# Causal attention beside a quantized FFN on eight cores: two weight blocks multiplied in f32, low halves on VectorE, FFN sums begun from x

## The edit

Blocks 0 and 1 of both weights are multiplied as they arrive, in f32, with one product instead of three; the other six are split as before. Every block has its own place in memory, so no load waits for a place. All low halves are made by VectorE, none by GpSimd. The column sums are spread over VectorE's list (CB's before the tiles, RB's between them), and ScalarE makes the statistics of four token tiles. ACC begins each chunk with x (and, for the last two chunks, with x plus the normalized x and, on even tiles, the bias), loaded into it, so the late additions of x and of the normalized x (hx, x0add) are gone; for the two chunks that the FFN handles first the normalized x is added in ht, half of it now by VectorE. The core of the diff:

```diff
+        def n_mm(t, ec, a, b):
+            kt, hf = divmod(t, 2)
+            ks, qs = slice(kt * 128, kt * 128 + 128), slice(hf * CW, hf * CW + CW)
+            w.wait_ge(d_w[ec], 32)
+            if ec < 2:
+                return tensor.matmul(PB[MBANK[t]][:], WF[1][ec][:, ks], WF[0][ec][:, qs],
+                                     start=(ec == 0), stop=False)
+            w.wait_ge(a_wq, ec - 1)
+            w.wait_ge(a_wk, ec - 1)
+            if (a, b) != (0, 0):
+                w.wait_ge(v_wl, 2 * (ec - 2) + a + 1)
+            return tensor.matmul(PB[MBANK[t]][:], WKT[a][:, ec - 2, ks], WQT[b][:, ec - 2, qs],
+                                 start=False, stop=(ec == ND - 1 and (a, b) == (1, 0)))
+        def pairs(ec):
+            return PAIRS if ec >= 2 else PAIRS[:1]
...
-        for ec in range(ND):
-            for t in range(7):
-                i = n_tile(t, [ec])
-                if ec == ND - 1:
-                    i.then_inc(p_n, 1)
...
+        for ec in range(ND - 1):
+            for a, b in pairs(ec):
+                for t in range(7):
+                    n_mm(t, ec, a, b)
+            if ec >= 5:
+                w.wait_ge(a_row, ec - 5)
+                row(3, ec - 5, PB[7]).then_inc(p_row, 1)
+        for t in range(7):
+            for a, b in PAIRS:
+                i = n_mm(t, ND - 1, a, b)
+            i.then_inc(p_n, 1)
...
         def w_lo(ec):
...
+            w.wait_ge(a_wq, ec - 1)
+            vector.tensor_tensor(WQT[1][:, ec - 2, :], WS[0][ec - 2][:], WQT[0][:, ec - 2, :],
+                                 ALU.subtract).then_inc(v_wl, 1)
+            w.wait_ge(a_wk, ec - 1)
+            vector.tensor_tensor(WKT[1][:, ec - 2, :], WS[1][ec - 2][:], WKT[0][:, ec - 2, :],
+                                 ALU.subtract).then_inc(v_wl, 1)
...
         def f2(n):
...
-            if k == 0:
-                w.wait_ge(d_acc[g], 16 * ci)
-                w.wait_ge(v_xu, ND)
-                w.wait_ge(p_f, n + 1)
-                vector.tensor_scalar(ACC[:, g, :], PB[ffn_bank(n)][:], sc, B2[:, g:g + 1], ALU.mult,
-                                     ALU.add).then_inc(v_f2, 1)
+            if K == 0:
+                w.wait_ge(v_xu, g + 1)
+            elif k == 0:
+                w.wait_ge(d_acc[g], 32 * ci)
...
         def ht(u):
+            f = HFR[(u - ND) % 5]
+            w.wait_ge(d_hf[(u - ND) % 5], 16 * ((u - ND) // 5 + 1))
+            w.wait_ge(d_hx[u % 2], 16 * ((u - 16) // 2 + 1))
+            gpsimd.tensor_tensor(f[:], f[:], HXR[u % 2][:], ALU.add).then_inc(g_ht, 1)
...
-        def x0add(dt):
-            w.wait_ge(g_hx, n_hx(dt) + 1)
-            w.wait_ge(g_oz, done["oz"])
-            w.wait_ge(g_acc, done["acc"])
-            gpsimd.tensor_tensor(ACC[:, dt, :], ACC[:, dt, :], HRR[1][:], ALU.add).then_inc(g_x0, 1)
-            done["x0"] += 1
...
+        def accld(i):
+            ci, dt = divmod(i, ND)
+            w.wait_ge(d_acc[dt], 32 * ci + 16)
+            if ci == 0:
+                src = xT_h[dt, :, 2 * CW:3 * CW]
+            else:
+                w.wait_ge(d_res[dt % 2], 64 * (ci + 2))
+                src = hX_h[2 - ci, dt]
+            sync.dma_start(out=ACC[:, dt, :], in_=src).then_inc(d_acc[dt], 16)
...
+        w_load(0)
         sync.dma_start(out=CST[:], in_=cst_h).then_inc(d_cst, 16)
+        w_load(1)
+        w_load(2)
+        xnat(0)
+        xnat(1)
+        w_load(3)
+        xnat(2)
+        xnat(3)
+        for ec in range(4, ND):
+            w_load(ec)
```

More of the change, by code:

```diff
@@ L220, in timetable @@
         extra += [(t, "xu", p), (t + 0.1, "xn", p), (t + 0.2, "col", p)]
+        if p >= 16 and p % 2 == 0:
+            extra.append((t + 0.3, "res", p))
     for q, (kind, a, b) in enumerate(GROUPS):
@@ L251, in timetable @@
         pool.append((t + 2, "hs", p))
-        sp.append((t + 1.5, "xnst", p))
         pool.append((t + 4.5, "xl", p))
-        t = max(t + 8, at["col", p] + 1.5)
+        r = t
+        if p < 16:
+            sp.append((t - 0.5, "xnst", p))
+        else:
+            if p % 2 == 0:
+                r = at["res", p]
+            else:
+                r = t + 5.8
+                pool.append((r, "res", p))
+            sp.append((r + 2, "rst", p))
+        t = max(t + 8, at["col", p] + 1.5, r + 1.5)
         act.append((t, "hh", p))
@@ L395, in build_nc @@
     W_AT = [R_AT[0], R_AT[1], R_AT[2], BB_AT]
-    WQT = [sb(f"WQT{i}", W_AT[i], [128, ND, D], BF16) for i in range(2)]
-    WKT = [sb(f"WKT{i}", W_AT[2 + i], [128, ND, D], BF16) for i in range(2)]
-    WST = [sb(f"WST{i}", (R_AT[4] if i < 4 else MW_AT) + 4096 * i, [128, D], F32) for i in range(8)]
+    WF = [[sb(f"WF{b}{e}", W_AT[2 * b + e], [128, D], F32) for e in range(2)] for b in range(2)]
+    WQT = [sb(f"WQT{i}", W_AT[i] + 4096, [128, ND - 2, D], BF16) for i in range(2)]
+    WKT = [sb(f"WKT{i}", W_AT[2 + i] + 4096, [128, ND - 2, D], BF16) for i in range(2)]
+    WS_AT = [[R_AT[4] + 4096 * i for i in range(4)] + [WQ_AT, WQ_AT + 4096],
+             [H_AT + 4096 * i for i in range(4)] + [MW_AT + 24576, MW_AT + 28672]]
+    WS = [[sb(f"WS{b}{i}", WS_AT[b][i], [128, D], F32) for i in range(ND - 2)] for b in range(2)]
+    WST = [sb(f"WST{i}", R_AT[4] + 4096 * i, [128, D], F32) for i in range(4)]
     QST = [[sb(f"QST{a}{i}", R_AT[4] + 8192 * a + 4096 * i, [128, D], I32) for i in range(2)]
@@ L404, in build_nc @@
     XNAT = [sb(f"XNAT{i}", XN_AT[i], [128, D], F32) for i in range(16)]
-    ACQ = [sb(f"ACQ{i}", H_AT + 4096 * i, [128, D], F32) for i in range(2)]
     G_AT = [R_AT[4], R_AT[0], R_AT[0], ST_AT]
-    XT_AT = [[G_AT[c] + 2048 * (i % 2) if c < 3 else ACC_AT + 2048 * i for i in range(ND)] for c in range(4)]
-    XT = [[sb(f"XT{c}{i}", XT_AT[c][i], [128, CW], F32) for i in range(ND)] for c in range(4)]
+    ACC = sb("ACC", ACC_AT, [128, ND, CW], F32)
+    XT = [[sb(f"XT{c}{i}", G_AT[c] + 2048 * i, [128, CW], F32) for i in range(2)] * 4 for c in range(3)]
+    XT.append([ACC[:, i, :] for i in range(ND)])
     XN = [[sb(f"XN{c}{i}", G_AT[c] + 4096 + 2048 * i, [128, CW], F32) for i in range(2)] for c in range(4)]
@@ L422, in build_nc @@
     BVB = sb("BVB", ST_AT + 4096, [128, D], F32)
-    HRR = [sb(f"HRR{i}", ST_AT + 8192 + 2048 * i, [128, CW], F32) for i in range(2)]
-    HFR = [sb(f"HFR{i}", ST_AT + 2048 * i, [128, CW], F32) for i in range(3)]
+    HFR = [sb(f"HFR{i}", ST_AT + 2048 * i, [128, CW], F32) for i in range(5)]
     YP = [sb(f"YP{i}", YP_AT + 2048 * i, [128, CW], F32) for i in range(2)]
@@ L470, in build_nc @@
     GMX = small("GMX", [1, 1])
+    AST = small("AST", [128, 3])
     NEGM = small("NEGM", [128, 1])
@@ L552, in att_bank, with n_bn @@
         return NFB + q % NAB
-    MBANK = [0, 1, 2, 3, 4, 5, 6, 0, 1, 2, 3, 4, 5, 6, 0, 7]
-    MFREE = [0, 0, 0, 0, 0, 0, 0, 1, 2, 3, 4, 5, 6, 7, 8, 0]
+    def n_bn(u):
+        return 2 * u + 2 if u < 4 else 2 * u - 6
+    MBANK = [0, 1, 2, 3, 4, 5, 6, 0, 1, 2, 3, 4, 5, 6, 7, 5]
+    MFREE = [0, 0, 0, 0, 0, 0, 0, 1, 2, 3, 4, 5, 6, 7, 0, 13]
+    MLAST = [7, 8, 9, 10, 11, 15, 13, 14]
     def n_row(c, r):
@@ L562, in prog_pe, with bias_col @@
         w = Waits(tensor)
-        def n_tile(t, ecs):
+        def n_mm(t, ec, a, b):
             kt, hf = divmod(t, 2)
[L566 to L579, removed]
+            ks, qs = slice(kt * 128, kt * 128 + 128), slice(hf * CW, hf * CW + CW)
[11 more added lines that the diff above has]
+            return PAIRS if ec >= 2 else PAIRS[:1]
+        def bias_col(b):
+            for i8 in range(ND):
+                i = tensor.matmul(PB[7][:, b * 8 + i8:b * 8 + i8 + 1], ACQ[b][:, i8 * 128:i8 * 128 + 128],
+                                  ONES[:, 0:1], start=True, stop=True)
+            i.then_inc(p_rc, 1)
         def row(c, r, ps):
@@ L585, in row @@
             return tensor.matmul(ps[:], ONES[:], ROWS[c][:, r, :], start=True, stop=True)
-        for ec in range(ND):
-            for t in range(7):
-                i = n_tile(t, [ec])
-                if ec == ND - 1:
-                    i.then_inc(p_n, 1)
[L592 to L602, removed]
-        for t in range(7, 16):
-            if t == 15:
-                w.wait_ge(a_rc, 1)
+        for ec in range(ND - 1):
[9 more added lines that the diff above has]
+            i.then_inc(p_n, 1)
+        w.wait_ge(a_row, 2)
+        row(3, 2, PB[7]).then_inc(p_row, 1)
+        for t in range(7, 16):
+            if t == 8:
+                w.wait_ge(v_ac, ND)
+                w.wait_ge(a_row, 3)
+                bias_col(1)
+            elif t == 14:
+                w.wait_ge(v_ac, 2 * ND)
+                bias_col(0)
+                w.wait_ge(a_rc, 2)
             w.wait_ge(v_n, MFREE[t])
-            n_tile(t, range(ND)).then_inc(p_n, 1)
+            for ec in range(ND):
+                for a, b in pairs(ec):
+                    i = n_mm(t, ec, a, b)
+            i.then_inc(p_n, 1)
         def ffn_free(n):
             if n < NFB:
-                w.wait_ge(v_n, 16)
+                w.wait_ge(v_n, MLAST[n] + 1)
```

(268 more changed lines are left out.)

140 lines of the change are left out of this document (48 added, 92 removed).

## What the kernel has to compute

```python
xn = layernorm(x)
q, k, v = xn @ Wq + bq, xn @ Wk + bk, xn @ Wv + bv
s = where(causal, q @ k.T / 32, -1e30)
e = exp(s - max(s over both token axes))
attn = (e / sum(e over both token axes)) @ v
h = layernorm(xn) * gamma + beta                  # (x - mu) * rsqrt(var + eps)
w1 = (fc1_q - 128) * fc1_scales                   # groups of 128 rows, 1024 x 4096
w2 = (fc2_q - 128) * fc2_scales                   # 4096 x 1024
ffn = xn + 0.5 * (silu(h @ w1 + b1) @ w2 + b2)
out = x + attn + ffn
```

## Where the time went without the edit

| what | value |
|---|---|
| median of 3 runs | 1760.31 us (1758.13 to 1761.77) |
| profiled execution's own time | 1756.1 us |
| its span (slowest core) | 1754.5 us |
| TensorE (PE) matmuls busy | 1678.3 us, 96% |
| VectorE (DVE) busy | 1294.8 us, 74% |
| GpSimd (POOL) busy | 1091.7 us, 62% |
| ScalarE (ACT) busy | 911.2 us, 52% |
| chain that ended last | PE 88%, DVE 3%, DMA 2% |
| granted clock, eight cores | 0.989 to 0.994 |

### One profiled run, no edit

One profiled execution on the slowest core, in us unless ns is written; L12 is line 12 of the kernel. 1 busy time (PEld: TensorE's weight loads), 2 busy tenths in 40 slices (PEclk: granted clock), 3 DMA queues, 4 the chain that ended last, 5 costly groups with the idle time before them and its releaser, 6 DMA issues.

```text
span 1754.5 us, 31711 instructions; the slowest of 8 cores (1747.1 to 1754.5 us)
## 1 busy us (share of the span) xinstructions
PE 1678.3 (96%) x7869; PEld 783.2 (45%) x8028; DVE 1294.8 (74%) x1805; ACT 911.2 (52%) x1407; POOL 1091.7 (62%) x889
## 2 busy tenths in 40 slices
PE   3899989999999999999999999999998899999998
PEld 1444434444445444444444444444444344444443
DVE  6778988878676997677776777677675676776665
ACT  2345666676554554445444878786444233333333
POOL 2653666667454686455455677777565696666666
PEclk9899999999999999999999999999999899999999
DMA  7517544455425342123226333433116574533223
GB/s 215 166 61 230 200 162 164 163 174 179 150 103 171 109 139 67 49 83 117 71 71 181 100 110 118 132 118 112 49 37 208 173 215 139 175 94 115 81 83 102
DMA packets 115278, 227.43 MB, mean 130 GB/s; under 512 B 14496, under 2 KB 21664, under 8 KB 115104
## 3 DMA queue, kind: packets, MB, share of 16 engines
q1 hardware_dynamic: 115104, 225.40, 40.3%
HBM read 161.39 MB, written 63.96 MB: 128 GB/s over the span
## 4 chain that ended last, share of the span: by engine, by line
PE 88%; DVE 3%; DMA 2%; issue 2%; POOL 2%; ACT 1%; SPq 0%; DVEq 0%; POOLq 0%; ACTq 0%
PE PB L650 12%; PE PB L639 12%; PE PB L640 12%; PE PB L648 12%; PE PB L710 10%; PE PB L728 9%; PE PB L697 9%; PE PB L747 8%; PE PB L575 5%; DMA HXR<-hX 2%; DVE YP L1128 1%; PE PB L585 1%; POOL HRR L1359 0%; DMA XNAT<-x 0%; DVE ROWS L1056 0%
## 5 line engine op out<-in xcount | busy, mean ns | idle before, releaser
L1332 POOL TENSOR_TENSOR ACC<-ACC,TMP 128x512 f32<-128x512 f32 x496 | 636.0, 1284 | 455.6 <-ACT TMP L854 454.7
L1128 DVE SCALAR_TENSOR_TENSOR YP<-PB,CST,YP 128x512 f32<-128x512 f32 x896 | 670.1, 748 | 216.7 <-PE PB L640 173.8
L854 ACT ACTIVATE TMP<-PB,CST 128x512 f32<-128x512 f32 x496 | 339.8, 685 | 651.4 <-PE PB L650 631.2
L1146 DVE SCALAR_TENSOR_TENSOR ACC<-PB,CST,ACC 128x512 f32<-128x512 f32 x496 | 370.5, 747 | 174.0 <-PE PB L650 153.0
L639 PE MATMUL PB<-H,Q 128*128 128x512 bf16 x1004 | 381.7, 380 | 17.4 <-DVE ACC L1146 10.8
L650 PE MATMUL PB<-Y,Q 128*128 128x512 bf16 x1007 | 382.9, 380 | 5.6 <-POOL Y L1321 3.8
L640 PE MATMUL PB<-H,Q 128*128 128x512 bf16 x1003 | 381.1, 380 | 1.7 <-DVE YP L1128 0.7
L648 PE MATMUL PB<-Y,Q 128*128 128x512 bf16 x989 | 375.8, 380 | 4.6 <-DVE YP L1128 3.0
L747 PE MATMUL PB<-PP,VT 128*128 128x512 bf16 (+3 forms) x949 | 263.3, 350 | 0.5
L710 PE MATMUL PB<-XC,BT 128*128 128x512 bf16 (+3 forms) x947 | 257.3, 347 | 0.7
L728 PE MATMUL PB<-WV,XC 128*128 128x512 bf16 x749 | 242.3, 379 | 0.8
(11 more groups left out here) (97 smaller groups left out, 1325.2 us busy)
## 6 DMA issues: line engine op xcount, KB each, us to landing
Q<-hq SPq DMA_DIRECT2D x192, 256.0 KB, 3.0
QST<-q SPq DMA_DIRECT2D x64, 512.0 KB, 4.8
hq<-Q SPq DMA_DIRECT2D x64, 256.0 KB, 2.4
XNAT<-x SPq DMA_DIRECT2D x16, 512.0 KB, 7.4
WST<-wqk SPq DMA_DIRECT2D x16, 512.0 KB, 8.9
XT<-xT SPq DMA_DIRECT2D x32, 256.0 KB, 4.7
hX<-XN SPq DMA_DIRECT2D x32, 256.0 KB, 2.3
HRR<-xT SPq DMA_DIRECT2D x32, 256.0 KB, 3.9
```

The costliest lines, as they stand in the source:

```text
L854: scalar.activation(TMP[u % 4][:], PB[ffn_bank(n)][:], AF.Identity, scale=sc).then_inc(a_f2, 1)
L1128: vector.scalar_tensor_tensor(YP[K % 2][:], PB[ffn_bank(n)][:], S1[:, k * 8 + g:k * 8 + g + 1], YP[K % 2][:], ALU.mult, ALU.add).then_inc( ...
L1146: vector.scalar_tensor_tensor(ACC[:, g, :], PB[ffn_bank(n)][:], sc, ACC[:, g, :], ALU.mult, ALU.add).then_inc(v_f2, 1)
L1332: gpsimd.tensor_tensor(ACC[:, g, :], ACC[:, g, :], TMP[u % 4][:], ALU.add).then_inc(g_acc, 1)
```

## Timing with the edit

Run time stayed within half a per cent, down by 0.3%.

The kernel after takes 1754.6 us (median of 8 runs) beside 1760.34 us of before (8 runs): ratio 0.997, 95% interval 0.9957 to 0.9983. The profiled execution's slowest core spans 1752.7 us. That is 5 to 6 us less, where 27 were forecast.

What follows compares the result with a forecast made beforehand. TensorE, busy 96% of the span, was taken to set the end, so only its waits pay: 1760 - 18 (opening) - 9 (late residual) = 1733 us, range 1721 to 1750.

Steps and rivals of the forecast that it cites:

- the direction: Whole kernel: faster than before, chance 0.92; 0.04 within 0.2%, 0.04 slower.
- where TensorE waited: The change pays in two places: the opening, and the stretch where the residual was added late.
- the second half of the opening: Remaining nine tiles with bias columns: about 56 us plus a 3 us wait, ending near 114 instead of 132.4 us.
- an opening forecast to gain 18 us: Opening: TensorE begins about 21 us earlier, first seven tiles end near 55 us, stage near 114 instead of 132.4 us.
- The step of the prediction that failed: Opening: VectorE's low halves, bias sums and statistics take about 41 us; remaining nine tiles about 56 plus 3 us wait.
- The f32 term: Opening: an f32 product costs 0.87 us, three bf16 ones 0.68; two blocks in sixteen tiles add 6 us.
- The low halves: Opening: VectorE makes all of them, twelve of 1.23 us each.
- The middle: Stretch where the residual was added late: reads gone for half the tiles, small adds for the rest; 9 us back.
- The way to the other side: ACC reloads hold TensorE some 10 us at three chunk ends, VectorE's list cancels opening's gain: about 1766 us; slower, chance 0.04.
- the forecast's "nothing" for the reloads: FFN chunks: the three reloads of ACC have about ten slots of slack each and should cost nothing.

## Looking back

### Why the prediction was wrong

Right was the direction, and where TensorE waited; wrong the size: 1733 us were forecast, 27 us less than before, and 1754.6 us came, 5 to 6 us less.

The main cause is the second half of the opening, in which the matrix NW is made: on the slowest core TensorE waited 18.1 us for the second set of weighted column sums (they carry the biases), which VectorE finished at 121.9 us. The forecast gave TensorE's last nine tiles of that product and the bias columns 59 us behind the first seven tiles, so that the product would end near 114 us. It took 83.7 us and ended at 139.5 us. The granted clock was 0.67 between 100 and 120 us, 1.00 until TensorE ran out of work at 103.9 us and 0.50 from 108 to 128 us, the lower of its two levels, 1.2 GHz: behind the wait the next two f32 products took 3.75 us instead of 1.88, the eight small products of the sums 3.55 instead of 1.84, and two f32 products took 3.75 us behind a 3 us wait at 59.7 us as well. So an opening forecast to gain 18 us lost 5 to 12, by the core, up to the FFN's first step.

The step of the prediction that failed: it counted VectorE's work for the low halves up to the end of the first seven tiles (41 us of it; the tiles ended at 55.8 us where 55 were forecast) and then let the remaining tiles run on TensorE's own time plus 3 us. It did not follow what the change had put on VectorE's list beside them, nor the one queue that feeds it. In that queue two kinds of transfers delay each other. The first loads of FFN weights overwrite weight blocks and so wait for column sums; the stores of the normalized x stand behind them; VectorE's next tile waits for those stores, and the next sums for that tile. From 57 to 122 us VectorE was busy 45.3 of 65 us: the list was held, not full. The Trainium skill, page "DMA: Bandwidth & Descriptors", section "Anatomy of one DMA — SWDGE (gpsimd) path", says that any semaphore wait of a transfer happens on the issuing sequencer before dispatch; the section is on transfers issued by GpSimd, and the trace shows the same for SyncE, which issues nothing from 62.9 to 84.0 us.

Shown by runs: with the four loads of FFN weights alone moved behind the stores, VectorE's last sum started 12.8 us earlier on one and the same core and TensorE's wait there fell from 17.8 to 6.2 us. With the second sums alone taken behind the last tile, the time fell by 11 to 13 us, and TensorE waited 11.1 us for the last tile's PSUM bank instead. With both, the FFN began at 117.6 instead of 138.9 us on the same core of the same chip, and the kernel took a median of 1733.8 us beside 1755.16 us of the changed kernel. With four transfers and eight small products in another place this code thus reaches the 1733 us that were forecast. That the sum then fits so well is partly luck: with both edits the opening gains 14 us where 18 were forecast and the late residual 14.5 where 9 were, and 5 us that the forecast did not have are lost between the two (means over eight cores, one profiled execution each).

The f32 term was right: two f32 products take 1.72 us at full clock, from the start of one instruction group to the next, 0.86 each, beside 0.22 for a bf16 one. The low halves too: 1.22 us each, made by VectorE while GpSimd makes none. In the kernel before, where GpSimd made some as well, one that VectorE made beside it took 3.14 us, and one made while GpSimd stood nearly idle 1.23 us:

```profile
26.17 3.14 DVE L1063 TENSOR_TENSOR WQT<-WST,WQT 128x1024 bf16<-128x1024 f32 x1
...
25.66 2.56 POOL L1298 TENSOR_TENSOR WQT<-WST,WQT 128x1024 bf16<-128x1024 f32 x1
28.19 3.10 POOL L1294 TENSOR_TENSOR WKT<-WST,WKT 128x1024 bf16<-128x1024 f32 x1
```

The Trainium skill, page "SBUF — State Buffer", section "SBUF: two separate sides", says that VectorE and GpSimd share one port pair, held by one at a time; the trace agrees, by the 3.14 and 1.23 us.

The middle, where x and the normalized x used to be added late, was under-sized: 9 us were forecast, from one wait of 7.34 us and the 12 us that TensorE stood idle from 1200 to 1400 us; the seven FFN steps there took 15.8 us less on core 0, 14.5 in the mean. The forecast counted neither the time lost there at a lower clock (0.83 from 1380 to 1400 us) nor the waits for the residual that go on to 1430 us. Leaving the late residual out of the kernel before took 17 us off it, which shows the cause.

The way to the other side that was named, ACC's reloads holding the one queue by 10 us at each of three chunk ends, came true at a small size. Between 200 and 1300 us TensorE waits 0.4 to 4.3 us for FFN weights, by the core, 2.9 us in the mean, all of it right behind the first two chunk ends, where ACC is reloaded; in the kernel before no core waits for them there. So the forecast's "nothing" for the reloads failed by about 3 us. This is some half of the 2 to 9 us, by the core, that the FFN's steps between the opening and the late residual take longer; the rest stays open, and no run isolated either part.

### What to carry to other kernels

When a change moves the first wait of an engine, go on to the next thing that each later stage needs, on every engine and in every queue: time saved ahead of a stage only counts if the work beside that stage is also ready earlier. In a queue that issues in order, a transfer that must wait for a late result should stand behind all transfers whose results the producer of that result needs. VectorE came late here with a busy share of 70%: before a list is called too long, see what its engine waits for, and what holds the queue that it waits for.

### What was not expected of the hardware

On one of the chips pairs of cores had a granted clock of 0.76 to 0.81 from 20 to 160 us, while core 4 of the same execution had 0.94 to 1.00 and cores 2 and 3, of the same die as the pair, 0.91 to 1.00. At 20 us the instructions are still those of the changed kernel. Core 1 (first) and core 4 (second) of the kernel with both edits, in one execution:

```profile
80.00:100.00 20.00, 20.00 (x66) 8.11 (x65) 18.78 (x17) 14.50 (x28) 14.57 (x10) 0.81 0.26 88
```

```profile
80.00:100.00 20.00, 19.89 (x77) 8.93 (x78) 18.79 (x17) 16.61 (x34) 14.57 (x10) 1.00 0.29 93
```

They spanned 1747.7 and 1721.0 us. The kernel before had pairs of cores with a mean clock of 0.973 to 0.977 on the same chip, beside 0.99 on the others, so the lower clock does not come with the change alone. On the other chip, where the changed kernel and the one with both edits stood side by side, no compared time had such a pair. Whether a denser opening makes them more frequent was not settled.
